# Logits of the first attention step of half B, one block later in TensorE's order

## The diff under test

The logits of step 8 stand behind block 87 (`AT_O - 1`) instead of behind block 86. All offsets of this step from exp on are one smaller, so that these parts keep their blocks: exp 88, weights 89, values 92 and 95, mean squares 93 and 97, apply 94 and 98. The shift, whose offset is 0, goes along with the logits to block 87. The issue of the key copy (`KD_AT[8]`, block 84) and of the values' load (`V4_AT[8]`, block 88) stay.

```diff
-BASE = ([AT["q", 1, 0] + 2 + 4 * u for u in range(8)] + [AT_O + o for o in (-2, 4, 10, 20, 27, 33, 41, 49)])
+BASE = ([AT["q", 1, 0] + 2 + 4 * u for u in range(8)] + [AT_O + o for o in (-1, 4, 10, 20, 27, 33, 41, 49)])
 KD_AT = [b - 5 for b in BASE]
 KD_AT[8] = AT["k", 1, 15] + 1
 V4_AT = [b - 1 for b in BASE]
 V4_AT[8] = max(V4_AT[8], AT_O)
...
 PART_NAMES = ("shift", "exp", "weights", "values0", "values1", "meansq0", "meansq1", "apply0", "apply1")
-STEP_AT = [(0, 0, 1, 4, 6, 5, 7, 5, 7)] * 8 + [(0, 2, 3, 6, 9, 7, 11, 8, 12), (0, 2, 3, 6, 9, 7, 11, 8, 12), ...
+STEP_AT = [(0, 0, 1, 4, 6, 5, 7, 5, 7)] * 8 + [(0, 1, 2, 5, 8, 6, 10, 7, 11), (0, 2, 3, 6, 9, 7, 11, 8, 12), ...
```

More of the change, by code:

```diff
@@ L64 @@
 PART_NAMES = ("shift", "exp", "weights", "values0", "values1", "meansq0", "meansq1", "apply0", "apply1")
-STEP_AT = [(0, 0, 1, 4, 6, 5, 7, 5, 7)] * 8 + [(0, 2, 3, 6, 9, 7, 11, 8, 12), (0, 2, 3, 6, 9, 7, 11, 8, 12), (0, 2, 3, 6, 7, 7, 11, 9, 13), (0, 2, 4, 8, 10, 9, 11, 10, 14), (0, 1, 3, 5, 9, 7, 11, 8, 12), (0, 2, 3, 6, 9, 8, 11, 8, 12), (0, 2, 3, 6, 10, 7, 11, 6, 11), (0, 3, 3, 6, 8, 7, 11, 8, 12)]
+STEP_AT = [(0, 0, 1, 4, 6, 5, 7, 5, 7)] * 8 + [(0, 1, 2, 5, 8, 6, 10, 7, 11), (0, 2, 3, 6, 9, 7, 11, 8, 12), (0, 2, 3, 6, 7, 7, 11, 9, 13), (0, 2, 4, 8, 10, 9, 11, 10, 14), (0, 1, 3, 5, 9, 7, 11, 8, 12), (0, 2, 3, 6, 9, 8, 11, 8, 12), (0, 2, 3, 6, 10, 7, 11, 6, 11), (0, 3, 3, 6, 8, 7, 11, 8, 12)]
 STEPS_BEFORE_LN2 = (11, 16)
```

## The program it belongs to

```python
q = _split_qk(x @ Wq.T, b, n) * SCALE
k = _split_qk(x @ Wk.T, b, n)
v = (x @ Wv.T).reshape(b, n, H, 2 * D).transpose(0, 2, 1, 3)
att = jnp.einsum('bnqd,bnkd->bnqk', q, k)          # 32 x 32 per token
att = jax.nn.softmax(att.astype(jnp.float32), axis=-1)
diff = att[:, :, :H, :H] - lam * att[:, :, H:, H:]
out = jnp.einsum('bnah,bhnd->bnad', diff, v)       # per token
out = out * jax.lax.rsqrt(jnp.mean(out * out, axis=-1, keepdims=True) + EPS)
out = out * (1.0 - LAM_INIT)
...
x = x + out.reshape(b, n, DIM) @ Wo.T + bo
...
h = silu(ln(x) @ w_gate) * (ln(x) @ w_up)          # 2048 -> 8192
x = x + keep_two_of_four(h) @ w_down
```

## Baseline

| what | value |
|---|---|
| time, median of 3 (us) | 1722.7 (1720.99, 1722.7, 1746.04) |
| profiled execution: its time, its span (us) | 1720.68, 1719.3 |
| spans of cores 0 to 7 (us) | 1719.3, 1710.7, 1713.0, 1718.5, 1718.0, 1713.5, 1710.2, 1715.3 |
| granted TensorE clock, mean | 0.995 to 0.999 |
| TensorE busy | 1677.9 us, 98% |
| VectorE, ScalarE, GpSimd busy | 59%, 28%, 12% |
| chain that ended last | TensorE 91%, VectorE 4%, DMA 3%, issue 2%, ScalarE 1% |
| TensorE's wait for `kd` before the logits of step 8, cores 0, 1, 2, 3, 4, 6 (us) | 4.8, 3.9, 4.7, 5.3, 4.8, 3.6 |

### One profiled run, no edit

How to read it: one execution, slowest core, us unless ns; L and a number is a source line. 1 busy time by engine, 2 the same in 40 slices (tenths; PEclk the granted TensorE clock), 3 DMA queues, 4 the chain that set the end, 5 groups by cost and what they waited for, 6 DMA issues and landing times.

```text
span 1719.3 us, 26506 instructions; the slowest of 8 cores (1710.2 to 1719.3 us)
## 1 busy us (share of the span) xinstructions
PE 1677.9 (98%) x8781; PEld 770.3 (45%) x8876; DVE 1022.3 (59%) x1568; ACT 489.5 (28%) x712; POOL 204.1 (12%) x269
## 2 busy tenths in 40 slices
PE   6999999899999999999999999999999999999998
PEld 3444444444444444444444444444444444444433
DVE  4040266378775465335367778547777755878764
ACT  3125565524453111000122223122222212232211
POOL 1171334210100101001000000110000111000011
PEclk9999999999999999999999999999999999999999
DMA  8596768576857646446522226982223785222196
GB/s 279 197 265 219 229 192 237 186 230 196 264 169 236 196 151 199 152 151 198 154 99 74 99 75 201 228 232 99 74 99 98 208 241 188 89 83 89 72 260 218
DMA packets 96436, 297.69 MB, mean 173 GB/s; under 512 B 19888, under 2 KB 20144, under 8 KB 94384
## 3 DMA queue, kind: packets, MB, share of 16 engines
q1 hardware_dynamic: 79312, 236.20, 45.7%
q0 software_dynamic: 16992, 59.78, 10.8%
HBM read 247.71 MB, written 37.75 MB: 166 GB/s over the span
## 4 chain that ended last, share of the span: by engine, by line
PE 91%; DVE 4%; DMA 3%; issue 2%; ACT 1%; SPq 0%; DVEq 0%; POOL 0%; ACTq 0%; POOLq 0%
PE pd L638 35%; PE pd L690 17%; PE lg L690 14%; PE po L690 10%; PE pm L690 7%; PE pd L624 5%; DMA ws<-wd 1%; DMA x1A<-xt 1%; PE pd L556 1%; DVE tcb L985 1%; PE lg L586 1%; DMA kd<-kB 1%; PE po L597 0%; PE pd L654 0%; PE pm L605 0%
## 5 line engine op out<-in xcount | busy, mean ns | idle before, releaser
L638 PE MATMUL pd<-act,ws 128*128 128x512 bf16 (+1 forms) x2525 | 558.3, 379 | 4.0 <-issue 1.5
L638 PEld LDWEIGHTS pd<-act,ws 128*128 128x128 bf16 (+1 forms) x2560 | 248.8, 98 | 296.7 <-issue 0.8
L532 POOL DMA_DIRECT2D acc<-stg x64 | 34.6, 540 | 570.6 <-DVE stg L1143 502.6
L624 PE MATMUL pd<-ws,act 128*128 128x512 bf16 x437 | 98.7, 382 | 1.2 <-issue 0.8
L690 PE MATMUL lg<-actt,ws 128*128 128x512 f16 x384 | 90.7, 379 | 0.0
L690 PE MATMUL po<-act,ws 128*128 128x512 f16 x384 | 90.7, 379 | 0.0
L690 PE MATMUL pm<-act,ws 128*128 128x512 f16 x384 | 90.7, 379 | 0.0
L690 PE MATMUL pd<-act,sw 128*128 128x512 f16 x384 | 90.7, 379 | 0.0
L690 PE MATMUL pd<-actt,ws 128*128 128x512 f16 x384 | 90.7, 379 | 0.0
L638 PE MATMUL pd<-hid,ws 128*128 128x512 bf16 x406 | 89.9, 379 | 0.5
L1224 DVE TENSOR_TENSOR hid<-gs,pd 128x512 bf16<-128x512 f32 x32 | 21.9, 686 | 94.1 <-PE pd L638 94.0
(11 more groups left out here) (212 smaller groups left out, 2429.7 us busy)
## 6 DMA issues: line engine op xcount, KB each, us to landing
ws<-wg SPq DMA_DIRECT2D x80, 512.0 KB, 4.4
ws<-wu SPq DMA_DIRECT2D x80, 512.0 KB, 4.3
ws<-wd SPq DMA_DIRECT2D x80, 512.0 KB, 5.9
ws<-wv SPq DMA_DIRECT2D x48, 512.0 KB, 6.1
stg<-acc SPq DMA_DIRECT2D x96, 256.0 KB, 8.4
ws<-wq SPq DMA_DIRECT2D x32, 512.0 KB, 5.8
ws<-wk SPq DMA_DIRECT2D x32, 512.0 KB, 4.9
ws<-wo SPq DMA_DIRECT2D x32, 512.0 KB, 5.7
```

Of the source, the lines that this page charges most:

```text
L532: e.dma_start(dst, stg[STG_SLOT[t]][:, :]).then_inc(st_out[STG_SLOT[t]], 16)
L624: ins = e.matmul(bank[:, :], act[hf][:, tok:tok + 128], w_slot(w)[:, 512 * (c % 4):512 * (c % 4 + 1)], start=(c == 0), stop=(c == NCH - 1))
L638: ins = e.matmul(bank[:, :], lhs[:, 128 * c:128 * (c + 1)], rhs, start=(c == 0), stop=(c == NCH - 1))
```

## Measured

New time over old: 0.9964, so close to no change.

The changed kernel takes 1716.53 us, the kernel before 1723.93 us (medians of 20 executions each, in one comparison). The ratio is 0.9964 with a 95% interval of 0.9957 to 0.9970, so the change saves about 6.2 us (1723.93 x 0.0036; the interval is 5.2 to 7.4 us). Executions in which one die ran at a visibly lower clock (up to 2043 us) are left out of the ratio but not of the medians; without them the medians are 1722.94 us (13 executions) and 1716.02 us (17). In a later comparison the same pair gave 0.9964 again (0.9951 to 0.9978).

What follows compares the result with a forecast made beforehand. TensorE was taken to bound the kernel, idle once for half B's keys; filling that gap starts the projection 4.2 us earlier, less 0.6 us for clock and later keys, 3.6 us gained: 1718.3 us, range 1715.0 to 1721.8 us.

Steps and rivals of the forecast that it cites:

- the value block fills the gap: Before half B's first logits: the last value block moves into the 4.76 us idle gap, from about 336.5 to 340.1 us.
- the keys land when they did: Before half B's first logits: the copy of half B's keys still lands at 341.06 us.
- 1.3 us of wait remain: TensorE before half B's first logits: about 1.3 us idle instead of 4.76, if keys land at 341.06 us.
- nothing new waits behind it: After the logits: shift on VectorE ends near 345 us, before the first projection block; exp, weights, values wait for nothing new.
- the sum of idle time and clock: From gap to output projection: its first matmul starts at about 342.4 us instead of 346.68, 4.2 us earlier.
- the discounts: At the gap: 0.6 us off for clock still falling (up to 0.9 us) and keys landing later behind early-freed weight slots.
- 3.6 us of gain: Whole kernel: the gain left after 0.6 us is taken off, giving a forecast of 1718.3 us.
- Its way to slower: At the gap: keys land 6.1 us later behind four loads (2 MB), projection starts 2.5 us later than now, 1725 us.

## Afterwards

### Why the prediction was right in its mechanism and low in its size

The main cause of the measured outcome: TensorE stood idle for the key copy of half B's first attention step, 3.6 to 6.0 us by core and 4.6 in the mean, and behind that gap it ran at half clock; with the last value block put into the gap the wait is 0.9 us in the mean and the clock stays at 1.00 on seven of eight cores there, and the kernel takes 6.2 us less (ratio 0.9964, interval 0.9957 to 0.9970). With the changed order kept and the keys issued one block later, the wait came back to 4.1 us, and the ratio to the kernel before was 1.0004: the gain hangs on the shorter wait, and not on the place of the block or of the logits as such.

- The prediction said that the value block fills the gap, that the keys land when they did, and that 1.3 us of wait remain. This held. On core 0 the copy takes 8.71 us instead of 8.84 after its last issue, the wait is 1.17 us, and over the eight cores the logits start at 340.4 us instead of 340.6 in the mean.
- It said that nothing new waits behind it on VectorE and ScalarE. This held: on no core does TensorE wait at the values of step 8 after the change, and on core 0 the shift, which it had ending before the first projection block does, ends at 346.08 us, where that block ends at 346.8 us.
- It said 4.2 us for the sum of idle time and clock, ahead of the discounts. This is the term that was mis-sized, in its part for the clock: about 0.8 of the 4.2 us, as the other 3.4 are idle time (4.76 less 1.3). It was read on core 0 alone, and there the sum nearly held, with 4.6 us measured, of which 3.6 are idle time. On core 0 the logits and the value block took 5.28 us, against 4.14 us with the clock at 1.00 (the mean in the run with 20 matmuls put into the gap), so the low clock cost 1.1 us. On cores 3, 4 and 5 the same two took 6.50, 6.67 and 6.56 us, 2.4 to 2.5 us too long, and in the mean of the eight cores 5.84, 1.7 too long. The whole piece up to the first projection block shortened by 4.6 us on core 0 and by 6.3 on core 3.
- It took off 0.6 us for a clock that may still fall and for keys that may land later. The second did not happen in the mean. The first happened on one core of eight in the trace (2.23 us of wait, and 28.7 us from the start of block 86 to the values, where the others have 25.2 to 26.4), and on three of eight in a second one. It cost 1.4 to 1.7 us on the cores that it hit, so 0.2 us in the mean of the first trace and 0.6 us in that of the second: the discount was of the right size.
- It forecast 3.6 us of gain and 1718.3 us; the gain measured is 6.2 us. The forecast stood on 1722 us for the kernel before, where the longer comparison gives about 1723, and the measured time of 1716.53 us lies in its range of 1715.0 to 1721.8 us. Of the 2.6 us between 3.6 and 6.2, 0.6 are the discount, 0.9 the difference of the traced 5.1 us to the 4.2 read on core 0, and 1.1 are not found between block 86 and the values (below).
- Its way to slower, keys that land behind the four weight loads that the earlier block releases, did not come. The DMA engines were as full in the gap as before (346 GB/s on core 3 while the value block ran, 317 GB/s over its gap before), and the keys were not later.

That the clock is a cause of its own, and not a mere companion of the idle time, is shown by the run that put 20 extra matmuls into the gap and moved nothing: the keys landed no earlier, TensorE did more, and the kernel took 2.6 us less (ratio 0.9985, interval 0.9975 to 0.9995), with the clock at 1.00 on all cores behind the gap. With 16 matmuls the ratio of 0.9992 (0.9983 to 1.0001) was not clear of 1, but the mean span of the eight cores was 1.2 us shorter, give or take 0.6. By the traces, then, of the 5.1 us gained between the start of block 86 and the values, 3.7 are idle time (4.6 less 0.9) and the other 1.4 the clock: 1.7 us lost per core before, less 0.2 for the fall on one core left after and 0.1 us more between the logits and the next block.

The granted clock has two levels here: windows that hold no change of it read 1.00 or 0.50, which are 2.4 and 1.2 GHz. The Trainium skill, TensorE: Matmul & The Clock Gate, Part 1, names the same two rates for the gate, a cold one of 1.2 GHz and a warm one of 2.4 GHz. The traces agree: 16 matmuls take 3.6 us at 1.00, and on core 3 before, where the windows behind the gap begin at 0.50 and have risen to 1.00 before the block ends, 5.95 us.

What stays open is 0.6 to 0.9 us: the mean span over many executions moved by 5.5 to 5.8 us, the stretches of two traces of each kernel by 4.9 in the mean. At most 0.4 us more, to the 6.2 us of the time, come from the slowest core, which stands 5.0 us above the mean before and 4.6 to 4.9 after.

### What to carry to other kernels

A wait of the bottleneck engine costs more than its idle time when the clock falls in it: count the matmuls behind the gap as well, by their time at half clock. Read such a cost on all cores, for it differed from 1.1 to 2.5 us between them here, and the slowest core sets the time. And when a gap can't be removed, work that has to be done anyway, moved into it, saves both; even useless matmuls saved 2.6 us (0.9 to 4.3). A few microseconds in a kernel of 1720 us are seen sooner in the mean span of all cores than in the time of the slowest.

### What the runs showed of the hardware that was not expected

The same idle time does not always bring the clock down. In front of the down projection TensorE waits 2.0 us for VectorE in every trace. Core 0 before, and then core 0 after:

```profile
788.50 2.75 PE L654 MATMUL pd<-hid,ws 128*128 128x512 bf16 x12 [2.02 <-DVE hid L1065]
```

```profile
784.98 4.39 PE L654 MATMUL pd<-hid,ws 128*128 128x512 bf16 x12 [2.02 <-DVE hid L1065]
```

The wait is the same to a hundredth, and the 12 matmuls behind it take 2.75 us once and 4.39 us the other time; the slow case stands on three of eight cores before and on five of eight after. The kernel alone does not decide it: second traces of the same two kernels have the slow case on six and on seven cores. So up to 1.7 us per core come and go from one execution to the next at a gap that the change leaves as it was. At the gap of the change it was alike. Waits of 0.43 to 1.42 us never brought the clock down, 1.72, 1.92, 2.23 and 2.47 us did on four cores, 2.07 and 2.49 us did not on two others, and every wait of 2.52 us and more did.

This is no threshold. Near 1660 us TensorE waits for the weights of the last blocks, and there even longer waits left the clock up. Cores 4 and 7 of the same trace of the changed kernel:

```profile
1660.22 3.35 PE L690 MATMUL po<-hid,ws 128*128 128x512 bf16 x8 [2.76 <-DMA ws<-wd]
```

```profile
1657.82 1.89 PE L690 MATMUL po<-hid,ws 128*128 128x512 bf16 x8 [3.48 <-DMA ws<-wd]
```

Behind 2.76 us of wait the 8 matmuls take 3.35 us at a granted clock of 0.50, behind 3.48 us they take 1.89 us at 1.00. The Trainium skill, TensorE: Matmul & The Clock Gate, Part 1, says that the gate's window runs freely and does not follow the kernel's start, so that the number of slow matmuls differs from run to run. The traces agree in that equal waits, 2.01 and 2.02 us in front of the down projection, end differently; the window itself they do not show.
